# Layer norms and max copies on ScalarE, the query's rotary swap in the next product's weights, layer 1 stacks of 96 rows

### What is the reference?

```python
def layer0_attention(x):
    q, k, v = heads(x @ c_attn_w.T + c_attn_b)            # 16 heads of 8
    q, k, v = q @ q2l_w.T + q2l_b, k @ kv2l_w.T + kv2l_b, v @ kv2l_w.T + kv2l_b   # latents of 32
    q = q * cos + rotate_half(q) * sin                     # the same for k
    k = k * cos + rotate_half(k) * sin
    att = softmax(causal((q @ wqk_w.T + wqk_b) @ k.T * 32 ** -0.5))
    return merge((att @ v) @ l2o_w.T + l2o_b) @ cproj_w.T + cproj_b

x = layernorm(x + layer0_attention(x))
x = layernorm(x + mixture_of_8_experts(x))   # top 1, each expert 128x128, 256 tokens at most
x = layernorm(x + layer1_attention(x))       # plain causal attention, scores of 8 channels
x = layernorm(x + mlp(x))                    # 128 -> 512 -> 128, relu, ternary weights
```

### What was edited?

The final step of the layer norms and the copy of the transposed maxima move to ScalarE; GpSimd now also multiplies the negated mean by the reciprocal deviation, so that ScalarE needs one scale and one shift. For queries ScalarE copies without the swap, and the cosine and the sine products go to TensorE as two operands of one accumulated product, the second against a swapped and negated copy of the weights; GpSimd's sum of the two is gone for queries. Keys keep the swap and the sum. Layer 1's stacks take 80 rows plus 16 for all heads in the same partitions 0 to 95, rows 48 to 79 being zeros that are written once. The lowest part of layer 1's splits and the last bias move from VectorE to GpSimd. The orders of all five engines are written anew.

```diff
-MAXROW = (96, 48)
+MAXROW = (96, 80)
+ZEROROWS = slice(48, 80)
...
 # GpSimd
             def power(it, which):
                 pool.wait_ge(var_ready, 2 * it.n + which + 1)
-                g.tensor_tensor(rstd[:, :], ve[:, :], neghalf[:, :], ALU.pow).then_inc(rstd_done, 1)
+                g.tensor_tensor(rstd[:, :], ve[:, :], neghalf[:, :], ALU.pow).then_inc(rstd_pow, 1)
+                pool.wait_ge(rstd_pow, 2 * it.n + which + 1)
+                g.tensor_tensor(shift[:, :], nmean[:, :], rstd[:, :], ALU.mult).then_inc(rstd_done, 1)
+
+            def split_low(it, o):
+                pool.wait_ge(split_m, 2 * it.m + o + 1)
+                g.tensor_tensor(parts1[:, it.par, o, 2, :], rest[:, o, :], parts1[:, it.par, o, 1, :], ALU.subtract)\
+                    .then_inc(split_l, 1)
+
+            def last_bias(it):
+                pool.wait_ge(x1_ready, it.n + 1)
+                b2 = b2row[:, :].rearrange("p (a c) -> p a c", a=1).broadcast_to([128, NT, C])
+                g.tensor_tensor(acc[:, :, :], x1[:, :, :], b2, ALU.add).then_inc(acc_ready, 1)
...
 # ScalarE
+                    a_.activation(BDWJ[0:64, :], BDW[64:128, :], ACT.Copy, scale=-1.0)
+                    a_.activation(BDWJ[64:128, :], BDW[0:64, :], ACT.Copy, scale=-1.0).then_inc(w_act, 1)
...
-                        for src, dst in ((slice(0, 64), slice(64, 128)), (slice(64, 128), slice(0, 64))):
-                            ins = a_.activation(tb[dst, a % 2, g * T:(g + 1) * T], ps[src, b, g * T:(g + 1) * T],
-                                                ACT.Identity, bias=lb[src, col:col + 1])
-                    ins.then_inc(swapped, 1)
+                        dst, src = tb[:, kind, g * T:(g + 1) * T], ps[:, b, g * T:(g + 1) * T]
+                        if kind == 0:
+                            ins = a_.activation(dst, src, ACT.Identity, bias=lb[:, col:col + 1])
+                        else:
+
+                            a_.activation(dst[64:128], src[0:64], ACT.Identity, bias=lb[0:64, col:col + 1])
+                            ins = a_.activation(dst[0:64], src[64:128], ACT.Identity, bias=lb[64:128, col:col + 1])
+                    ins.then_inc(biased, 1)
...
+            def max_evac(it, half):
+                ready(act, "MT", it, half)
+                a_.activation(mT[:, it.par, half, :], ps[0:MAXROWS, S1[0], :].bitcast(BF16)[:, 0:T], ACT.Copy)\
+                    .then_inc(taken[S1[0]], 1)
...
+            def normalise(it, which):
+                act.wait_ge(rstd_done, 2 * it.n + which + 1)
...
+                for n in range(NT):
+                    last = a_.activation(dst[:, n, :], src[:, n, :], ACT.Identity, bias=shift[:, n:n + 1],
+                                         scale=rstd[:, n:n + 1])
+                last.then_inc(signal, 1)
...
 # TensorE
             def query_product(it, pair):
                 free("W", it, pair)
-                pe.wait_ge(rope_sum, 4 * it.m + 2 * pair + 1)
-                pe.wait_ge(w_dve, BDW_DVE)
+                gone(pe, "P", it, 1 + 2 * pair)
+                pe.wait_ge(rope_mul, 4 * it.m + 2 * pair + 1)
+                pe.wait_ge(w_act, 4)
                 b = bank("W", it, pair)
-                mm(ps[:, b, :], BDW[:, :], rq[:, pair * 512:(pair + 1) * 512], start=True, stop=True).then_inc(full[b], 1)
+                mm(ps[:, b, :], BDW[:, :], qc[:, pair, :], start=True, stop=False)
+                mm(ps[:, b, :], BDWJ[:, :], qs[:, pair, :], start=False, stop=True).then_inc(full[b], 1)
...
             def head(tile_, it, h, rows, cols):
-                if it.layer == 0:
-                    return tile_[0][it.par][0:rows, h, cols]
-                return tile_[1][it.par][64 * (h // 8):64 * (h // 8) + rows, h % 8, cols]
+                return tile_[it.layer][it.par][0:rows, h, cols]
...
 # VectorE
-                v.tensor_scalar(ve[:, :], mv[:, :, 1], EPS, None, ALU.add).then_inc(var_ready, 1)
-
-            def normalise(it, which):
-                dve.wait_ge(rstd_done, 2 * it.n + which + 1)
...
-                for n in range(NT):
-                    last = v.tensor_scalar(dst[:, n, :], src[:, n, :], mv[:, n, 0:1], rstd[:, n:n + 1],
-                                           ALU.subtract, ALU.mult)
-                last.then_inc(signal, 1)
+                v.tensor_scalar(ve[:, :], mv[:, :, 1], EPS, None, ALU.add)
+                v.tensor_scalar(nmean[:, :], mv[:, :, 0], -1.0, None, ALU.mult).then_inc(var_ready, 1)
```

More of the change, by code:

```diff
@@ L106 @@
     "ACT": {
-        "a": ("PREP", range(3)),
+        "a": ("PREP", range(4)),
         "p": ("P", range(5), range(3)),
@@ L113 @@
         "e": ("E", range(12), range(12)),
+        "t": ("MT", range(2), range(2)),
         "o": ("O", range(2), range(2)),
         "f": ("F", (2,), (2,)),
+        "n": ("N", (0,), (0,)),
         "g": ("F", (4, 5, 7), (4, 5, 6)),
+        "y": ("N", (1,), (1,)),
     },
@@ L137 @@
         "m": ("MUL", range(4), ()),
-        "d": ("ADD", range(4), ()),
+        "d": ("ADD", range(2), ()),
         "r": ("XR", (0,), (0,)),
+        "s": ("SPLIT", (), range(2)),
+        "b": ("B2", (), (0,)),
         "n": ("POW", (0,), (0,)),
@@ L154 @@
     "PE": """
[L155 to L159, removed]
@@ L160 @@
[L160 to L162 removed]
+        paaavaaappppwzwzzzzzpzpvzzpwmzpmmzmmpmmmmmtmpmpmzeewteepzemoemmzepeemoemempeotmwmopmmffmeepfeewfteeo
+        mpmmeeommgemegmmeeotmgomgmffmeeggegeewggtepvoofvpfweempeemgmemgeommpogvgftfggpggwgmeepmeefeemfmpmmoo
@@ new lines @@
+        wtgmgmmeemeegemeogmggogtpgpgvpwffmeepfeemmfpmeeommgwgtommgmeegmeggeegogemmgpopmffmmfmtfmpmeewgteepge
+        veopwgeogegggeemgeeogmommppffmmfmfmpmmtgmpgmeeweegpegeotwgggopvgeemgeempemeoommpffmmfmfmmtmmpgpgpgee
+        pgegggteeogegmmoeeeemememmomommffmtmfvfpmmmmeepgegpeeoeggogggtmmgmmgmmeememeeeovtpompffmmefetevmepem
+        foeemmepememeogemmogtpogmmpgfeetvefmepfememommefeoeemmpeemmogmtpgomgmmgfeetmefmeemfemoeemfeoeemoemmm
+        gogftvfgmmpfgeetpvmfeemmpemeomeempeoeemmgpemmotgomgmmeegfeetmmefeofmmfoeemmememeemtgomvgomgeemmgfetv
@@ L163 @@
+        eefmeofmmefeoeemmememogmtgomgmeegfeetefofefeeeoeeeoggoggffffgggg
     """,
     "DVE": """
[L165 to L168, removed]
@@ L169 @@
-        hpmmsmmtmmhtgfmyfpmmspmfmsngmmhmmmtmmhtgfmypfmmpmfssngmmhmmmtmmmhtgfmyfpmmspfmmnsgmmhmmmtmmhgtffymmm
-        fmngmmhmmmmtgmmyhftffnggffyfnggy
+        aaaaappapzpwkzwzkzzzzzpzpmwzmmpmmkmmhmmpmmzmkhmpzwzmpmmzmpmmhmpkmwkmmffmhpfwmmmmmmghmcmimmpffmimihik
+        wiipfpmwmmmgcmmihkffpiiipiwimmpmmkfmmhwmgmcmmimpmihikiipipffmwpmfmmkmmhgwcmimpmmiikiimimmffhmmpfmmmp
+        hwgpckiwpiikimimimmffmmpfmhmmpmmgmpckiwhpiwikiimimmpmmffmmhmfmmppgcpimmihiiiimmmmmmhmmmffmmfmmphpgci
+        mmiimmimmimmimmhpmhffmmpmmfmmhpmmmmpmmhgffmmmpmmfmmhpmmmmmmhgfmfmmmmfhmmmmffmmphgpmmmmfmmphmmmmpmmmh
@@ L171 @@
+        gfmfmmmfmmhmmmmmhmmgffmmmfmmhmmmmmhgfffgfffg
     """,
     "ACT": """
[L173 to L176, removed]
@@ L177 @@
-        veefoeeeegeegogfggg
+        paaaavppppwkwkppvpwpkptpkpeetweepeeepeeoeepektwkopeepfeewteepneegoeegeetogeekeeewtepvofvypweeneegepe
+        gkpogvtpwkeepeefeeypontwggeeeeeegkotppvpwyeepfkeepeengwtgoegeekeeepopyftpneewgeepkgeetvpwogeekeeeeop
+        pyfpntgpkgeeweepgeetwkopveeeepeeoypsftnpsgpsgpsegeeteeeoeeeeeyeotfpvpnepgeesgeesegoteeeeeepytpvospet
+        eevfpeeseeepeneeoegstgposgetpeeveypeefseeoeepenesgtgogeteeeyeefeeeoeeengogtpvgpsftepevseepyeeeepenee
+        opegstsgogeeeteeeyfoeeeeneetgvgogeeeteeveyfeeoeeenegtgogeeeteefyeeeeoeneeggogyfngggy
@@ L178 @@
     """,
     "POOL": """
[L180 to L183, removed]
+        mmmdmdmmdmmdmccccmcccrmccccdmcdccmcccncrcmcccccdccccccmynrccmcccdcmmdccmyccccmnrccccccdmymdccmccnrcc
+        mcdcccccmynrmccdccmccmdccccccymnrmdmccccmccdccccccysnrssscccccccycccccnrcccsccsccccccyccsccccsnccccc
@@ L184 @@
+        rcbcsscycccccsccncccrcsbcyccccccccncccrbscycccsccncccrccbcsscccycccnccccccbrcccycccccncccrcbcccycccc
+        ncccrccbynby
     """,
     "SP": """
-        xxffkqqkxqkmfmxqkmqkmxqkfksmqmfqxksmfkmqxqksmfkmqqkxsmfkmqqkxsmfqkmxkqsqqmxkkmqkqskxxfmfmqkqmkmsfqkm
-        qmksqqkmmkxsxfqkqmkmsfqkqmmksfqkmqkmsfmsmss
+        xxffqkqkxqkmxkmqfmkxqkmqfmkqmsxfqkmqskfmqxkmsqkfmqkxsmfqmkqkxsfmkqmqxksqqmkkmqkqkmfsxxfxqkmqmkmsxqkm
+        qkmfxsqkqmkfmqskqmkmfqskmqkmqskfmqkfmsmmsss
     """,
@@ L293, in build @@
         BDW = sb("BDW", [128, C])
+        BDWJ = sb("BDWJ", [128, C])
         BDM = sb("BDM", [128, C])
@@ L316, in build @@
         xT = sb("xT", [128, 2, T])
-        t1 = sb("t1", [128, 2, 2 * T])
+        qc = sb("qc", [128, 2, 2 * T])
+        qs = sb("qs", [128, 2, 2 * T])
+        kc = sb("kc", [128, 2 * T])
+        ks = sb("ks", [128, 2 * T])
         tb = sb("tb", [128, 2, 2 * T])
-        t2 = sb("t2", [128, 2, 2 * T])
-        rq = sb("rq", [128, NG * T])
         rk = sb("rk", [128, NG * T])
@@ L324, in build @@
         parts1 = sb("parts1", [128, 2, 2, 3, T], BF16)
[L325 to L328, removed]
```

(110 more changed lines are left out.)

42 lines of the change are left out of this document (6 added, 36 removed).

### Where does the old version spend its time?

How to read it: one execution, slowest core, us unless ns; L and a number is a source line. 1 busy time by engine, 2 the same in 40 slices (tenths; PEclk the granted TensorE clock), 3 DMA queues, 4 the chain that set the end, 5 groups by cost and what they waited for, 6 DMA issues and landing times.

```text
span 501.3 us, 9940 instructions
## 1 busy us (share of the span) xinstructions
PE 420.1 (84%) x3317; PEld 274.5 (55%) x3353; DVE 366.2 (73%) x1036; ACT 259.1 (52%) x533; POOL 211.1 (42%) x315
## 2 busy tenths in 40 slices
PE   3777799787988889797698898999999999999754
PEld 3445556555655656565465554655665656556433
DVE  3366858868998998969889597686778678675241
ACT  4644098825656575574553442346637464555510
POOL 2444167824556483664632222333425242353410
PEclk9857789979999999989889796799999999999876
DMA  5555131611314124041243222121223212210000
GB/s 158 102 89 81 47 80 49 112 32 47 92 27 111 43 66 104 18 100 53 48 91 61 60 59 65 26 62 44 64 53 82 68 34 64 52 46 19 5 10 10
DMA packets 50423, 30.51 MB, mean 61 GB/s; under 512 B 6507, under 2 KB 50038, under 8 KB 50358
## 3 DMA queue, kind: packets, MB, share of 16 engines
q1 hardware_dynamic: 50086, 29.88, 26.4%
q10 hardware_dynamic: 288, 0.01, 0.0%
HBM read 6.40 MB, written 2.10 MB: 17 GB/s over the span
## 4 chain that ended last, share of the span: by engine, by line
PE 33%; issue 7%; DVE 5%; POOL 2%; ACT 2%; SPq 1%; DMA 1%; POOLq 0%; DVEq 0%; ACTq 0%; another core or an unknown queue 0%
PE ps L922 4%; PE ps L902 3%; PE ps L992 3%; PE ps L873 3%; PE ps L996 3%; PE ps L985 3%; PE ps L875 2%; PE ps L907 2%; SPq L496 1%; PE ps L867 1%; PE ps L828 1%; PE ps L925 1%; DVE x L1227 1%; PE ps L943 1%; POOL rstd L578 1%
## 5 line engine op out<-in xcount | busy, mean ns | idle before, releaser
L573 POOL TENSOR_SCALAR_AFFINE_SELECT prob<-prob 128x256 f32<-128x256 f32 (+1 forms) x192 | 94.0, 499 | 105.2 <-ACT prob L682 102.4
L682 ACT ACTIVATE prob<-ps 128x512 f32<-128x512 f32 x192 | 107.2, 596 | 37.2 <-PE ps L902 23.5
L1194 DVE TENSOR_REDUCE nm<-ps 128x2 f32<-128x512 f32 x128 | 84.8, 683 | 17.6 <-PE ps L875 17.1
L637 ACT ACTIVATE tb<-ps,lb 64x256 f32<-64x256 f32 x128 | 60.0, 469 | 48.2 <-PE ps L823 46.5
L555 POOL TENSOR_TENSOR t<-tb,cst 128x512 f32<-128x512 f32 x32 | 41.1, 1286 | 53.2 <-ACT tb L637 53.2
L578 POOL TENSOR_TENSOR rstd<-ve,neghalf 128x2 f32<-128x2 f32 x32 | 22.6, 706 | 95.8 <-DVE ve L1216 95.3
L873 PE MATMUL ps<-KS,QS 96*128 96x256 bf16 (+1 forms) x256 | 50.2, 278 | 8.5 <-DVE nm L1194 2.5
L902 PE MATMUL ps<-QS,KS 112*128 112x256 bf16 (+1 forms) x256 | 47.0, 287 | 3.6 <-DMA QS<-mT 1.3
L1190 DVE TENSOR_REDUCE nm<-ps 128x4 f32<-128x512 f32 x64 | 43.7, 683 | 6.2 <-PE ps L869 3.6
L922 PE MATMUL ps<-prob,vaug 128*32 128x256 f32 x512 | 42.3, 401 | 1.5 <-issue 0.8
L1295 DVE SCALAR_TENSOR_TENSOR acc<-ps,gate,acc 128x128 f32<-128x128 f32 x128 | 35.8, 344 | 7.8 <-PE ps L985 7.4
(11 more groups left out here) (198 smaller groups left out, 765.3 us busy)
## 6 DMA issues: line engine op xcount, KB each, us to landing
KS<-parts SPq DMA_DIRECT2D x48, 128.0 KB
QS<-parts SPq DMA_DIRECT2D x48, 128.0 KB
QS<-parts SPq DMA_DIRECT2D x96, 32.0 KB
KS<-parts SPq DMA_DIRECT2D x96, 32.0 KB
QS<-mT SPq DMA_DIRECT2D x32, 64.0 KB, 2.5
xin<-x SPq DMA_DIRECT2D x8, 128.0 KB, 3.0
xf<-x SPq DMA_DIRECT2D x8, 128.0 KB, 2.3
x_scratch<-xo SPq DMA_DIRECT2D x8, 128.0 KB, 1.8
```

The costliest lines, as they stand in the source:

```text
L573: g.affine_select(out=v, in_=v, compare_op=ALU.is_ge, fill=0.0, base=0, pattern=[[0, heads], [1, TILE]], channel_multiplier=-1).then_inc(c ...
L637: ins = a_.activation(tb[dst, a % 2, g * T:(g + 1) * T], ps[src, b, g * T:(g + 1) * T], ACT.Identity, bias=lb[src, col:col + 1])
L682: a_.activation(prob[:, (12 * it.n + k) % NP, :], ps[:, S2[k % 2], :], ACT.Exp).then_inc(taken[S2[k % 2]], 1)
L1194: v.tensor_reduce(nm[:, it.par, 1, h:h + 2], ps[:, b, :].rearrange("p (h t) -> p h t", h=2), AX.X, ALU.max, negate=True).then_inc(taken[b], 1)
```

### How long did it take before?

| | |
|---|---|
| time, median of 3 runs | 506.97 us (502.7 to 506.99) |
| profiled execution | 502.99 us, span 501.3 us |
| mean granted TensorE clock in it | 0.913 of full speed |
| TensorE matmul busy | 420.1 us (84%) |
| VectorE busy | 366.2 us (73%) |
| ScalarE busy | 259.1 us (52%) |
| GpSimd busy | 211.1 us (42%) |
| VectorE: final step of the layer norms (L1227), three shapes | 17.3 + 5.4 + 5.3 us |
| VectorE: lowest part of layer 1's splits (L1182), last bias (L1253) | 7.5 + 3.8 us |
| GpSimd: sums of the query's rotary embedding (L567) | 20.9 us |
| GpSimd: power of a layer norm (L578), mean of one | 706 ns |
| TensorE's waits for layer norms' results (L954 for L1227) | 8.6 us in 10 waits |

### What was expected?

VectorE and TensorE were taken to share the limit in layer 0, TensorE alone in layer 1. Gains of 5 to 8 us in layer 0, 2 plus part of 8.6 in layer 1, and 2 from the clock gave 496 us, between 482 and 512.

### Did it help?

The kernel now needs 5.3% less time.

The changed kernel takes 477.7 us (median of 4 runs, 476.7 to 480.8) against 504.9 us before: a ratio of 0.947 with a 95% interval of 0.940 to 0.955. The profiled execution took 476.78 us, its span is 475.3 us where it was 501.3.

A forecast was written before the change was run, and what follows sets the result against it.

The forecast's parts named there:

- The loads themselves: Work per engine: VectorE loses net 40 us, about 15 in layer 0; TensorE's query product there goes from 21 to about 42.
- The feared other side: Layer 0: TensorE's extra 21 us lengthen it, chains between engines setting waits; about 518 us; slower by over 1%: chance 0.18.

The follow-up runs named there:

- the fold alone in the old orders: Kernel before with only the query's two accumulated products, without GpSimd's sum and the query's swap, 64-row stacks, orders of before: 503.0 us against 505.9, ratio 0.992.

### Why the forecast had the direction right and the size wrong

The forecast was 496 us, a gain of 11; the kernel took 477.7 us, a gain of 27. The main cause has two halves. In layer 1, the stacks of 96 rows took away a wait inside TensorE that the profile counts as busy time: put alone into the old kernel they took it from 507.1 to 493.9 us. In layer 0, the moved work together with newly written orders closed TensorE's idle time: the whole change in the old orders took 490.9 us.

**"The 96-row stacks change no column count, so I give them nothing."** This is the step that failed. The column count is the same, and so are the durations of the products, but what lies between two products is not. Going from a product with 48 rows of contraction to one with 128 took 202 ns from start to start, and from 96 rows 109 ns; going back took 215 against 112 ns. Layer 1 did this around nearly every group of score products, 119 times each way. On the way to the 128 rows the difference is about one load of weights (96 ns): behind 96 rows it ran under the product before, behind 48 rows it started only 4 ns before its own product. With the 96-row stacks alone in the old kernel, the time fell from 507.1 to 493.9 us (ratio 0.975), layer 1 from 166.8 to 156.8 us, and TensorE's busy time in it from 157.1 to 143.0 us at the same clock of 0.96. Put back to 64 rows in the changed kernel, they made layer 1 165.6 us long again. In the Trainium skill, the page "TensorEngine Tiling (Array Packing)" states under Key Properties that changing the tiling mode drains TensorE, and lists under Available Configurations a mode of two row tiles of 64 rows each. This trace would fit that, with about 93 and 103 ns for a passage one way and back; but no row names the mode that a product ran in, so that a drain is what costs them is not shown.

**"In layer 1 TensorE alone is the limit, with 95 of 100 us busy, so it can gain only part of its last 5%, say 2 us."** That TensorE was the limit is right for the old kernel: with VectorE's relief alone, and 17 us less to do on VectorE in layer 1, that layer took 166.4 us where it had taken 166.8. That a busy engine has no more to give is wrong: some 14 of its 157 busy us went with the passages. Layer 1 became 12.6 us shorter.

**"In layer 0 TensorE becomes the limit alone, goes to 95% and gains 5 to 8 us."** It went from 83 to 90 us of 100, not to 95, and still layer 0 fell by 17.7 us, from 249.3 to 231.6 between the row maxima (the forecast had put its length at some 270). TensorE's idle time in it fell from 40.9 to 23.5 us, which is the whole gain in length; its busy time stayed at 208 us although the doubled product added 14. Fewer stretches at half clock gave back about 8 of these 14, by an estimate: TensorE was busy 30.8 us at half clock in layer 0 before and 15.1 after, and products of 128 columns that started 56 ns apart at full clock started 107 ns apart at half. What gave back the other 6 is not shown. What opened layer 0 is neither part alone. With VectorE's work put back in the changed kernel it took 502.6 us and layer 0 254.0, with the query's sum put back 502.3 and 255.4; with the fold alone in the old orders the kernel was at 0.992 of before, with the relief alone at 0.989, and with everything in the old orders it took 490.9 us and layer 0 245.8. Only parts and new orders together gave 477.7 and 231.6. The forecast reckoned from loads and took the orders as given; 13 us of the gain needed them. Which letters of which engine's order do it was not tried, nor orders written anew for one part alone, which might make that part worth more than these runs show.

**"The denser TensorE should meet fewer stretches at a lower granted clock, say 2 us."** Right in kind, too small. At a granted clock of 0.5, which is 1.2 GHz, the trace before spent 86.9 us of its span and the trace after 55.6. In 19 runs of the same old kernel the mean clock lay between 0.916 and 0.889, and a straight line through them gives 3.6 us more time for each 0.01 less, which is about 10 us more at half clock (2 x 0.01 x 507): some 0.35 us for each at half clock (0.32 without the three longest runs). The 31 us fewer would then be worth 10 or 11 us, by this estimate. They are not counted as a third cause beside the two, because the clock fell after stretches in which TensorE idled, and those the other two made fewer. In the trace before, TensorE was busy 2.2 to 3.6 us of the 5 us before each of the eight falls between 45 and 460 us, where 4.4 was its mean; but not every such stretch brought a fall (busy 2.6 us from 110 to 115 us, and full clock in the 5 us behind it). Stretches of the kernel before (columns: the stretch, its length, busy us of TensorE, weight loads, VectorE, ScalarE, GpSimd, then granted clock, DMA share and GB/s):

```profile
235.00:240.00 5.00, 2.82 (x12) 1.38 (x12) 4.82 (x14) 2.21 (x5) 4.01 (x5) 1.00 0.00 1
240.00:245.00 5.00, 4.17 (x22) 3.54 (x24) 3.46 (x8) 1.89 (x5) 1.80 (x2) 0.66 0.22 54
300.00:305.00 5.00, 3.40 (x23) 1.70 (x22) 4.76 (x14) 0.38 (x1) 1.37 (x2) 1.00 0.33 90
305.00:310.00 5.00, 4.33 (x23) 2.34 (x23) 3.68 (x16) 1.25 (x4) 0.00 (x0) 0.52 0.26 68
```

Twice TensorE worked about 3 of 5 us while VectorE worked nearly all of them, and the clock was low in the next 5. After the change, one such fall, 17 us long, is left between the start and the tail:

```profile
250.00:255.00 5.00, 3.56 (x29) 2.24 (x27) 4.79 (x18) 0.75 (x3) 0.99 (x2) 1.00 0.19 52
255.00:260.00 5.00, 4.06 (x17) 3.05 (x18) 1.18 (x3) 2.35 (x7) 1.91 (x4) 0.58 0.19 48
```

**The loads themselves** were sized well: VectorE lost 43.4 us (some 40 were expected), the doubled query product costs 14 us more (21 were expected), and TensorE's waits for the layer norm's result fell from 8.6 to 5.2 us although its chain has a step more. The feared other side, longer chains that turn the doubled product into lost time and some 518 us, did not come: even with the fold alone in the old orders the kernel took 503.0 us against 505.9, so the doubled product was paid for, without a gain worth the name.

### What carries over to other kernels?

A busy engine may be waiting inside: where small and large contractions alternate on TensorE, compare the time from start to start across the change of shape with that between like shapes, look in the rows of the weight loads whether the load runs under the product before, and try padding the small contraction with rows of zeros, which cost no columns (here 32 rows of zeros made a layer of 167 us 10 us shorter). In a tightly ordered pipeline such as this one, work that leaves an engine may pay in full only when the orders are written anew (here 13 us of 27), so neither a part alone in the old orders nor a part taken out of the new ones tells what it is worth; cross the two before you judge. And where the granted clock falls behind an idle stretch of TensorE, that stretch costs more than its own length.

### What did the hardware show that was not expected?

The passage between products of 48 or 64 rows and of 128 took 93 ns more one way and 103 ns more the other than the passage between 96 or 112 rows and 128, nearly as much as a whole bf16 product of 256 columns takes from start to start (109 ns). On the way to 128 rows that is a load of weights (96 ns) that did not run under the product before. The same kernel's time moved by 11.8 us over 19 runs on one chip, with its mean granted clock between 0.916 and 0.889. ScalarE's last step of a layer norm takes 487 ns for 128x128 with a scale and a shift per row, more than VectorE's 375 ns for the result of an item, but less than the 579 ns that VectorE took for the one in the middle of an item (all means; VectorE's single ones took 334 to 1300 ns).
